# Writing one half of a split operand from ScalarE, and moving the router's matmuls behind the first product

### What is the reference?

```python
for _ in range(LOOPS):                      # LOOPS = 2
    zn = _rmsnorm(z, norm_w)
    x = zn.reshape(T, D)
    combine = _combine_weights(x, w_macro, w_micro)      # softmax of the router's logits, top-k
    h = jax.nn.silu(jnp.einsum('td,efd->tef', x, w1))    # 8 experts, F = 256
    y = jnp.einsum('tef,edf->ted', h, w2)
    mixed = jnp.einsum('ted,te->td', y, combine)
    z = z + mixed.reshape(B, S, D)
```

### Which lines change?

Three things are changed in the second run's entry. ScalarE now runs two activations on the bank of the transposes, the first into `x_hi`, the second into `xT`; VectorE no longer makes `x_hi` there and only subtracts. The logits' matmuls move from ahead of the three score units to behind the first chunk's product, and their bank is taken in that order. The first chunk of the second run, which now takes the other bank, has the same matmuls as before.

```diff
--- before.py
+++ after.py
@@ -271,9 +271,11 @@
 
         turn, x_order = {}, []
         for loop in range(LOOPS):
-            x_order += [("zT", loop, 0), ("lg", loop, 0)] if loop else []
+            x_order += [("zT", loop, 0)] if loop else []
             for c in range(C0):
                 x_order.append(("u", loop, c))
+                if loop and c == 0:
+                    x_order.append(("lg", loop, 0))
                 if c % 2 and c >= 3:
                     x_order.append(("y", loop, (c - 3) // 2))
                 if loop and c == MPT_C:
@@ -593,6 +595,7 @@
                         e.wait_ge(w.z_ok, of.z_ok + NT * ((E0 - ACT_EXPERTS) * loop + m - ACT_EXPERTS + 1))
                     elif kind == "zT":
                         e.wait_ge(w.xT_ok, of.xT_ok + 2)
+                        e.wait_ge(w.lo_ok, of.lo_ok + 2)
                     elif kind == "lg":
                         e.wait_ge(w.lg_ok, of.lg_ok + 2)
                     else:
@@ -679,6 +682,10 @@
                         set_rows()
                     if c is not None:
                         chunk(loop, c)
+                        if loop and c == 0:
+                            bank_free("lg", 1, 0)
+                            e.wait_ge(w.xT_ok, of.xT_ok + 2)
+                            logits(x_of("lg", 1, 0), w.lg_ps)
                         if q == V_AT:
                             v_product()
                         if c % 2 and c >= 3:
@@ -699,10 +706,6 @@
                             e.wait_ge(w.zs_ok, of.zs_ok + t + 1)
                             i = e.transpose(x_of("zT", 1, 0)[:, t * P:(t + 1) * P], zs[:, t, :], ident)
                         i.then_inc(w.zT_ps, 1)
-                    elif q == C0 + 2:
-                        bank_free("lg", 1, 0)
-                        e.wait_ge(w.xT_ok, of.xT_ok + 2)
-                        logits(x_of("lg", 1, 0), w.lg_ps)
                     for n in range(UNITS):
                         if (UNIT_AT if b else UNIT_FIRST)[n] == q:
                             unit(n)
@@ -899,6 +902,7 @@
                             weighted(loop, (c - 3) // 2)
                     elif q == C0 + 2:
                         e.wait_ge(w.zT_ps, of.zT_ps + 2)
+                        a(x_hi[:, :], x_of("zT", 1, 0), ACT.Copy, scale=f_("norm_w")).then_inc(w.hi_ok, 1)
                         a(xT[:, :], x_of("zT", 1, 0), ACT.Copy, scale=f_("norm_w")).then_inc(w.xT_ok, 1)
                     if b:
                         late(b - 1, q, ACT_AT)
@@ -1436,7 +1440,10 @@
                         for t in range(NT):
                             ts(zs[:, t, :], z[:, t, :], rstd[:, t:t + 1], None, ALU.mult).then_inc(w.zs_ok, 1)
                     if q == C0 + 2:
-                        split_x(w.xT_ok, of.xT_ok + 2, xT, x_hi, x_lo, w.hi_ok, of.hi_ok + 2, w.lo_ok)
+                        e.wait_ge(w.hi_ok, of.hi_ok + 2)
+                        e.wait_ge(w.xT_ok, of.xT_ok + 2)
+                        e.tensor_tensor(x_lo[:, :], xT[:, :], x_hi[:, :].bitcast(F32), ALU.subtract
+                                        ).then_inc(w.lo_ok, 1)
                     if q == C0 + 3:
                         router0_a(of, 2, x_of("lg", 1, 0))
                         router0_ranks()
```

### What did one profiled run look like?

How to read it: one execution, slowest core, us unless ns; L and a number is a source line. 1 busy time by engine, 2 the same in 40 slices (tenths; PEclk the granted TensorE clock), 3 DMA queues, 4 the chain that set the end, 5 groups by cost and what they waited for, 6 DMA issues and landing times.

```text
span 1227.1 us, 19106 instructions
## 1 busy us (share of the span) xinstructions
PE 1117.4 (91%) x7002; PEld 729.6 (59%) x7002; DVE 860.2 (70%) x1903; ACT 773.7 (63%) x1450; POOL 409.9 (33%) x347
## 2 busy tenths in 40 slices
PE   5899998999999998999989999899998999899767
PEld 4664476735767266763668446674576726676246
DVE  8776598656985489664895668965699548965272
ACT  3447684486655866478654777557675586647753
POOL 4222153413343153421524215352244314351042
PEclk9999998999989999999989999999999999999978
DMA  5100200011000110002000020001100010000000
GB/s 211 38 2 16 67 10 2 1 47 53 1 2 10 54 36 1 3 11 74 15 1 3 11 80 10 3 1 37 63 1 2 10 54 29 1 3 11 1 1 9
DMA packets 21572, 30.10 MB, mean 25 GB/s; under 512 B 2628, under 2 KB 17349, under 8 KB 21221
## 3 DMA queue, kind: packets, MB, share of 16 engines
q1 hardware_dynamic: 21480, 28.89, 7.3%
HBM read 20.07 MB, written 8.81 MB: 24 GB/s over the span
## 4 chain that ended last, share of the span: by engine, by line
PE 72%; ACT 15%; DVE 9%; issue 3%; POOL 1%; ACTq 0%; DVEq 0%; POOLq 0%
PE ps_u L621 18%; ACT probs L913 8%; PE ps_u L721 6%; PE ps_u L416 6%; PE ps_s L637 5%; PE ps_u L417 4%; PE ps_u L420 4%; PE ps_s L653 4%; PE ps_m L381 3%; PE ps_y L557 2%; PE ps_y L511 2%; PE ps_m L557 2%; DVE z L1416 2%; PE ps_m L511 2%; DVE smax L1391 2%
## 5 line engine op out<-in xcount | busy, mean ns | idle before, releaser
L1391 DVE TENSOR_REDUCE smax<-ps_s 128x2 f32<-128x1024 f32 x256 | 303.0, 1218 | 60.5 <-PE ps_s L637 59.8
L913 ACT ACTIVATE probs<-ps_s 128x1024 f32<-128x1024 f32 x256 | 245.3, 1023 | 42.6 <-PE ps_s L653 42.1
L621 PEld LDWEIGHTS ps_u<-w_sb,hid 128*128 128x128 f32 x2048 | 243.0, 192 | 38.0 <-ACT hid L897 25.5
L621 PE MATMUL ps_u<-w_sb,hid 128*128 128x128 f32 x2048 | 253.3, 277 | 10.3 <-ACT hid L897 9.8
L897 ACT ACTIVATE hid<-ps_u 128x512 f32<-128x512 f32 x256 | 151.6, 598 | 143.5 <-PE ps_u L420 140.8
L976 POOL TENSOR_TENSOR z<-z,part_y 128x512 f32<-128x512 f32 x96 | 130.9, 1364 | 165.4 <-ACT part_y L881 164.4
L881 ACT ACTIVATE part_y<-ps_u,cw 128x128 f32<-128x128 f32 x384 | 109.7, 370 | 93.7 <-PE ps_u L621 88.5
L721 PE MATMUL ps_u<-probs,v_aug 128*32 128x512 f32 x1024 | 136.4, 604 | 13.2 <-ACT probs L913 7.1
L416 PE MATMUL ps_u<-x_hi,w_hi 128*128 128x512 f32 x256 | 125.3, 490 | 6.2 <-ACT part_y L881 3.6
L637 PE MATMUL ps_s<-k_st,q_st 64*128 64x512 bf16 x512 | 92.4, 396 | 20.1 <-DVE smax L1391 19.9
L417 PE MATMUL ps_u<-x_hi,w_lo 128*128 128x512 f32 x256 | 103.5, 404 | 0.0
(11 more groups left out here) (292 smaller groups left out, 1912.2 us busy)
## 6 DMA issues: line engine op xcount, KB each, us to landing
scr_q<-work SPq DMA_DIRECT2D x8, 384.0 KB, 3.2
scr_k<-work SPq DMA_DIRECT2D x8, 384.0 KB, 2.5
q_st<-scr_q SPq DMA_DIRECT2D x32, 96.0 KB
k_st<-scr_k SPq DMA_DIRECT2D x32, 96.0 KB
x_next<-in_x SPq DMA_DIRECT2D x8, 256.0 KB, 2.7
q_st<-scr_q SPq DMA_DIRECT2D x32, 64.0 KB
k_st<-scr_k SPq DMA_DIRECT2D x32, 64.0 KB
out<-outb SPq DMA_DIRECT2D x8, 256.0 KB, 2.8
```

The lines of the kernel that those rows point to most:

```text
L621: i = e.matmul(bank[:, t * P:(t + 1) * P], hid[:, m % RING, t * P:(t + 1) * P], w2_sb[:, m, :], start=c == 0, stop=c == 1)
L913: a(probs[:, v % 2, 2 * pair:2 * pair + 2, :], ps_s[:, 2 * pair:2 * pair + 2, :], ACT.Exp, scale=float(HD) ** -0.5).then_inc(w.p_ok, 1)
L1391: e.tensor_reduce(smax[:, t, first:first + 3:2], ps_s[:, bank:bank + 2, :], AX.X, ALU.max).then_inc(w.max_ok, 1)
```

### How long did it take before?

| | before |
|---|---|
| median of 3 executions | 1228.13 us (1226.67 to 1231.31) |
| profiled execution | 1229.21 us, span 1227.1 us |
| mean granted TensorE clock | 0.972 |
| TensorE matmuls busy | 1117.4 us, 91% of the span |
| VectorE busy | 860.2 us, 70% |
| ScalarE busy | 773.7 us, 63% |
| GpSimd busy | 409.9 us, 33% |
| share of the chain that ended last | TensorE 72%, ScalarE 15%, VectorE 9% |

### What happened to the run time?

The edit cost 0.69% of the run time.

| | before | after |
|---|---|---|
| median | 1227.8 us (1225.65 to 1231.31, 6 executions) | 1236.07 us (1232.02 to 1239.32, 6 executions) |
| ratio | | 1.0069, 95% interval 1.0053 to 1.0085 |
| span of the profiled execution | 1227.1 us | 1234.4 us |
| mean granted TensorE clock | 0.972 | 0.965 |
| VectorE busy | 860.2 us | 849.7 us |

What follows compares the result with a forecast made beforehand. TensorE was taken as bound by VectorE briefly, then by its own work; displaced logits less the earlier start gave +0.6 to +0.8 us a batch (5 to 6.5 us), plus 1 us for low clock: 1235 us, range 1229 to 1243.

Steps and rivals of the forecast that it cites:

- The term for the displaced work: Logits behind the first chunk displace about 1.03 us; earlier start returns 0.25 to 0.45; 5 to 6.5 us over 8 batches.
- the term for the clock: TensorE's idle stretch, longer without the logits' 1.03 us of matmuls, was expected to favour low clock: 1 us added.
- dropping VectorE's cast: Cast to x_hi leaves VectorE's queue (0.42 us); maxima, third score unit and first chunk come 0.45 us earlier.
- the engine that sets the time behind the wait: TensorE after the third unit's wait: busy 3.00 of 3.00 us at half clock, so added work moves the end.
- VectorE's wait of 1.5 us for the logits: VectorE waits about 1.5 us more for the moved logits, but has slack later.
- The strongest counter-case: Earlier restart ends low stretches sooner, worth about 1.7 us in each of up to five batches: 1225 us; faster 0.07.

Runs made afterwards that it cites:

- the second pair: The kernel before and the changed kernel, each unchanged and executed once more for a second trace: 1229.33 us (ratio 1.0014) and 1234.03 us (ratio 1.0044).

### Why was the prediction right?

It named the direction, the place and the size (1235 us against 1236.07; 0.7% more in the first set of executions, 0.4% in the second), but the nearness of the number is partly luck. The term for the displaced work was too large (5 to 6.5 us forecast, about 4 us measured), the term for the clock was too small (1 us forecast, 5 to 7 us measured), and one part of the difference it did not see at all. In what follows, a batch's period is the time from its transposes between the two runs to those of the next batch, and its entry is the first 16 us of that.

**What the change removes.** The prediction said that dropping VectorE's cast brings the third score unit and the first chunk 0.45 us earlier. The third unit does come 0.46 us earlier (4.78 against 5.24 us after the transposes), and the first chunk directly behind it. With the split moved to ScalarE alone the batch period fell by 0.5 us at equal low clock, and yet the kernel took 1226.95 us, the same as before (ratio 0.9969 to 1.0016): ScalarE delivers xT 0.6 us later there, TensorE waits for it ahead of the logits, the third unit comes only 0.2 us earlier, and seven entries instead of five have 6.8 us of half clock.

**What it adds.** The prediction said that the logits leave a wait of TensorE where they were free, and displace about 1.03 us of other work. With the logits moved alone the period grew by 0.8 to 1.0 us at equal low clock, and the kernel took 1242.45 us. Together the two parts gave +0.5 us a batch at equal low clock (147.1 against 146.6 us), where +0.6 to +0.8 had been forecast. Over eight batches that is 4 us. TensorE is the engine that sets the time behind the wait, as the prediction had it: of the 16 us of the changed kernel's entry it is busy for 13.36, and the 2.64 us left are the one wait.

**The low clock.** The mis-sized term is the clock: the prediction added 1 us for it. Without the logits TensorE's idle gap grew from 1.89 to 2.64 us, and the entries of the two traces of the changed kernel have 61 and 58 us of half clock, against 44 us in both traces of the kernel before. No entry is at 3.4 us any more, where three of eight were, and some are at 10.2 us. A stretch of 6.8 us costs 2.7 us (146.6 us with it, 143.9 us with the gap filled), 0.4 us for each us, so the 14 to 17 us more are 5 to 7 us. The displaced work and the low clock together account for the seven periods, to within 0.5 us, from the first entry to the eighth. In the first pair of traces they are 9.8 us longer: 7 times 0.5 is 3.5, and 17 us more of half clock in those seven entries, times 0.4, are 6.8. In the second pair they are 7.2 us longer, against 3.5 and 4.1.

The width of the gap does not set the length of the low stretch alone; it also goes with the moment at which the clock falls. From the second batch on, in both traces of the kernel before, the clock fell 4.65 to 5.09 us after the transposes where it stayed low for 6.8 us, and 5.19 or 6.85 us after them where it stayed low for 3.4 us. In the two traces of the changed kernel it fell after 4.62 to 6.39 us where it stayed low for 6.8 us, and after 4.36 and 4.45 us where it stayed low for 10.2 us. For falls later than 5.1 us the kernel before thus has 3.4 us and the changed one 6.8 us, which fits the wider gap. But the kernel with the split alone, whose two waits sum to 1.87 us against 2.07 us before, had 51 us of half clock against 44. How much of the 14 to 17 us comes from the wider gap, and how much from the moments at which the new periods meet the clock's changes, stays open.

**The cause of the loss is therefore the removal of the logits from TensorE's wait.** With this move alone the kernel took 1242.45 us, and with the split alone 1226.95 us, against 1227.91 us before. The move puts the logits' work behind the first chunk, and where the gap grows the low stretches hold more time. By the sums above the clock carries more than half of the loss (6.8 of 10.3 us and 4.1 of 7.6 us). That the rest needs the low clock as well is shown by filling the gap with matmuls that compute nothing of use: the low stretches went (15 of 16 entries of two traces at full clock), the kernel before took 1215.92 us and the changed one 1211.05 us. At full clock the whole change costs only 0.1 us a batch (144.0 against 143.9 us). The logits take 1.71 us at half clock (about 2 us had been forecast) and 0.96 us at full, which is likely why the displaced work costs 0.5 us there; no run separates it further. VectorE's wait of 1.5 us for the logits was not tried by itself, but behind the transposes TensorE has no wait in the entry other than the 2.64 us ahead of it, so the trace does not show it on TensorE's path.

**The strongest counter-case**, that the earlier restart would end the low stretches sooner, went the other way: no low stretch at an entry of the changed kernel was shorter than 6.8 us. The restart was earlier by 0.46 us, but the gap began 1.2 us earlier.

**What the prediction did not see.** The changed kernel reaches the first batch's transposes 2.3 to 3.4 us later, though nothing of the change stands ahead of them. Windows of 4 us there, with PEclk third from the end, first of the kernel before, then of the changed kernel:

```profile
22.00:26.00 4.00, 1.38 (x9) 0.89 (x8) 3.62 (x18) 1.06 (x5) 0.00 (x0) 1.00 0.23 73
26.00:30.00 4.00, 3.46 (x22) 2.84 (x22) 3.83 (x6) 2.24 (x8) 2.03 (x2) 1.00 0.37 106
...
38.00:42.00 4.00, 3.26 (x23) 2.52 (x21) 3.23 (x3) 2.91 (x8) 0.00 (x0) 1.00 0.33 100
```

```profile
22.00:26.00 4.00, 1.44 (x10) 0.96 (x8) 3.62 (x18) 0.99 (x4) 0.00 (x0) 1.00 0.25 72
26.00:30.00 4.00, 3.79 (x20) 3.66 (x20) 3.86 (x5) 1.24 (x3) 2.04 (x2) 0.67 0.33 102
...
38.00:42.00 4.00, 3.21 (x10) 1.10 (x10) 3.83 (x5) 3.11 (x9) 0.00 (x0) 0.50 0.38 110
```

TensorE has the same matmuls, within 0.3 us at the same times, up to 27 us (1.38 and 1.44 us busy from 22 to 26, and a wait of 2.75 and 2.77 us until 26.1 and 26.2 us), and then the clock falls to half in the changed kernel and not in the one before. All three traces of kernels with both parts of the change show it, all five traces of the other kernels tried have either nothing (three) or one stretch of 3.4 us at 36 us (two), which leaves them at 61.2 to 62.1 us. The order of the program's instructions does not explain this, since up to there it is the same. Here too one and the same gap was followed by low clock in one trace and not in the other. Whether it goes with the program in some other way or with the chance of eight traces stays open. The end of the run, 153.7 to 162.4 us in two traces of the changed kernel and 156.6 to 159.5 us in two of the one before, differs from execution to execution; pairs of traces therefore show anything from +7 to +15 us. By the granted clock the executions line up roughly: the changed kernel took 1231.87 and 1232.02 us at a mean clock of 0.969 and 1239.32 us at 0.962, and the kernel before took 1230.78 to 1231.33 us at 0.969 and 1223.7 us at 0.977. The order is not strict: one execution of the kernel before took 1227.88 us at 0.967.

### What carries over to other kernels?

Work that stands in a wait of TensorE is not only free, it can also hold the granted clock up; whoever moves it away should look at the gap it leaves as well as at the place it goes to. Where each batch shows a stretch at half clock behind a gap of 2 us, a few matmuls without use in that gap are worth trying first: here they gave 1.1% on the kernel before and 2% on the changed one, and left no difference between the two that their intervals can tell apart. Compare variants by stretches with equal granted clock before judging the work itself, and look at when in the batch the clock falls.

### What did the runs show of the hardware?

Idle gaps of TensorE of 1.2 and 1.9 us, with 3.3 us of nearly dense matmuls between them (0.18 us idle), were enough to bring the granted clock to 0.50 (1.2 GHz), and the half clock went on for 3.4, 6.8 or, with the wider gap, 10.2 us, though TensorE was soon busy again for 3.00 of 3.00 us. One 3.4 us stretch remained in one filled entry of 16, and it cost 1.2 us (145.1 against 143.9 us). The low stretches at the entries had the same lengths in the same batches in both traces of the kernel before; those at the end of the run did not. From the second batch on, the clock fell 4.65 to 5.09 us after the transposes for 6.8 us, and 5.19 or 6.85 us after them for 3.4 us, in the kernel before; in the changed one it fell after 4.36 and 4.45 us for 10.2 us, and after 4.62 to 6.39 us for 6.8 us. In the first batch the same idle gap of 2.8 us, with the same matmuls around it, was followed by half clock in the trace of the changed kernel and by full clock in that of the kernel before.
